# Two wide compares for left rows, folds of gathered rows in eight steps, and re-placed pieces in a GNN and FFN kernel

## The chip, the cores and the metric

The kernel runs on one core of one Trainium2 chip. The metric is the device time of one execution in microseconds (us). Before the change it is 604.02 us, the median of 3 runs (603.57 to 604.32).

## The reference, cut to what is computed

```
x = x + gnn(adj, layernorm(x))        # x: 8 x 1024 x 128, adj: 8 x 1024 x 1024 of 0 and 1
x = x + ffn(layernorm(x))
# gnn: each node takes its first 25 neighbours (lowest column numbers), the maximum of
# their features per channel; at most 25 neighbours: the maximum with 0 as well
agg = X[idx].max(axis=2);  out = relu(concat([X, agg]) @ W + b)
# ffn: in 128 -> 256, two layers (a shared expert and the one of 16 that the batch's route names,
# plus the residual, relu), out 256 -> 128
```

## The kernel before, in words

**Stages.** There are 8 batches. The program runs through 10 stages s of 44 positions p (`positions()`, line 412). In stage s every engine does pieces of three batches: it prepares batch s (masks of the adjacency, ranks of the edges, normalised rows), it takes the neighbour maximum of batch s-1, and it runs the layers of batch s-2. Each engine has its own instruction stream, written out by tables of positions (lines 103 to 165): within an engine the order is fixed by the position at which a piece stands, and inside one position by the order of the calls in that engine's loop. Engines wait for each other by semaphores only. A table entry that moves without passing another piece of the same engine leaves that engine's stream as it was.

**Neighbour maximum of the low-numbered edges.** `TURNS` lists 24 turns for each batch. For 22 of them an engine makes a one-hot matrix (which source row is the r-th neighbour of each node), on ACT, POOL or DVE (`ACT_HOT`, `POOL_HOT`, `DVE_HOT`), four or five turns ahead. PE multiplies it with the two-part rows `xsplit` into one of two accumulators `slot_ps` (line 982), and DVE folds the result into `acc` by a maximum (`fold`, line 1226). PE's turn n waits until DVE has folded turn n-2 (`wait_folded_turn`).

**Left rows.** Nodes whose edges exceed the table `CAPS` are listed, at most 128 for each batch, and their adjacency rows are fetched by POOL (`left_rows`, line 705, writing `left_adj`, which lies in `h0`). ACT makes a mask of them, SP transposes it (`left_at`, line 581), and the turn `ORDERED` gives PE's ranks of these edges in `slot_ps`. DVE's `keep_left` (line 1245) compares each of 8 blocks of 128 columns with its threshold `least` and multiplies with `down`; a max instruction gives the next 8 neighbours, and two small instructions turn them into `left_idx`. POOL then gathers 7 rows by `left_idx` (line 722), DVE folds them to `left_max`, ACT and POOL split that in two parts (`left_split`, lines 880 and 729), and PE's last turn, `LEFT`, spreads it over the nodes. The turn LEFT of a batch ends its list of turns, and the next batch's turn 0 follows.

**Hub rows.** The first 128 nodes of each batch have many neighbours. DVE finds their 25 by max and match-replace (`top_piece`), POOL gathers 25 rows into `gath` by indirect DMA (line 686; the places of the 25 are in `GATHER_AT`, beginning late in stage s and ending in the middle of stage s+1), and DVE folds them in two halves of two pieces each (`reduce_half`, line 1380, placed by `REDUCE_AT`): the first 13 rows end in `half_max`, the other 12 and `half_max` in `hub`. Each step of these folds ends with a drain, in which DVE waits for its own result.

**POOL's stream.** Beside the gathers POOL makes 5 one-hot matrices for each batch (lines 702 and 697), `zero_rows`, and `split` (line 674), the low part of `xsplit`, at `SPLIT_AT` 27.

**SP's stream.** SP issues the loads, the transposes of masks and, in stage 2, the first load of each expert's folded weights into `wst` (`load_expert`, line 522, from position `FIRST_W_AT` on); in later stages these loads follow the layer that frees the buffer. Line 514 loads `xs`, line 581 transposes the left mask. In stage 1 the 34 weight matrices are transposed on PE, folded on DVE and stored.

Of the kernel before, what the change touches and what calls it, by code (L numbers as in the profile page):

```python
# [15 lines left out]
P = 128  # L16
# [32 lines left out]
    (6, 1), (2, 2), (0, 1), (1, 1), (1, 3), (2, 1), (1, 2), (5, 2), (0, 3), (0, 2), (5, 1), (7, 2), (3, 1),  # L49
    ORDERED, (0, 5), (2, 3), (4, 2), (7, 1), (0, 4), (3, 2), (3, 3), (4, 1), (6, 2), LEFT]  # L50
# [9 lines left out]
ACT_HOT = [0, 4, 5, 6, 7, 10, 17, 19, 20, 21, 22]  # L60
# [12 lines left out]
def gnn_ffn_program(nc, x, adj, gnn_W, gnn_b, route_id, Wi, bi, Wr, br, Ws, bs, Wo, bo, out):  # L73
# [32 lines left out]
    NORM_AT = [2, 6]  # L106
# [4 lines left out]
    RANK_PE = [[10, 14, 18, 22, 22, 23, 23, 24], [17, 20, 22, 24, 27, 30, 37, 38]]  # L111
    RANK_ACT = [[19, 19, 22, 27, 27, 27, 30, 32], [17, 21, 24, 26, 27, 30, 37, 39]]
    TOP_AT = [[5, 7, 8, 14, 15, 21, 22, 24], [12, 12, 12, 15, 17, 18, 21, 26]]
    ROWS_AT = [24, 30]
    ADJ_NEXT_AT = [13, 28]
    REDUCE_AT = [[7, 10, 31, 35], [13, 28, 35, 35]]
# [13 lines left out]
    LAYER_ACT = [[17, 17, 22, 22, 25, 25, 26, 27], [27, 29, 29, 32, 34, 35, 36, 39]]  # L130
# [4 lines left out]
    GATHER_AT = [[12, 22, 25, 25, 28, 32, 32, 33, 34, 43, 44, 47, 47, 52, 54, 58, 59, 60, 60, 62, 62, 62, 62, 62,  # L135
        65], [34, 34, 34, 38, 38, 38, 43, 45, 45, 48, 50, 52, 52, 54, 54, 54, 56, 61, 62, 66, 70, 70, 71, 71, 73]]
    FIRST_W_AT = 11
    TOTALS_AT = 37
    COUNT_AT = 43
# [4 lines left out]
    FIND_AT = 8  # L144
# [7 lines left out]
    LEFT_LO_AT = 40  # L152
    ROUTE_AT = 25
    PICK_AT = 30
    ZERO_AT = 24
    SETUP_AT = 11
    FIRST_AT = 11
# [20 lines left out]
    with ExitStack() as ctx:  # L178
# [82 lines left out]
        gath = sb("gath", [P, TOPK, C])  # L261
        score = sb("score", [P, HUBS, N], F16)
        half_max = sb("half_max", [P, C])
# [9 lines left out]
        left_score = h0[:, :, :].rearrange("p t c -> p (t c)")  # L273
        left_adj = left_score.bitcast(I32)
# [928 lines left out]
        def _(dve):  # L1203
            def step(ins):
                dve.drain()
# [39 lines left out]
            def keep_left(b):  # L1245

                n = b * NT + Q_ORDERED
                dve.wait_ge(s_slot, n + 1)
                if b > 0:
                    dve.wait_ge(s_h0T, 2 * b)  # L1250
                for jt in range(NG):
                    part = left_score[:, jt * P:(jt + 1) * P]
                    ins = dve.scalar_tensor_tensor(out=part, in0=slot_ps[n % 2][:, jt * P:(jt + 1) * P],
                                                   scalar=least[:, jt:jt + 1],
                                                   in1=down[:, jt * P:(jt + 1) * P], op0=ALU.is_gt, op1=ALU.mult)
                ins.then_inc(s_max, 1)
                dve.drain()
                step(dve.max(left_top[:, :], left_score[:, :]))
                step(dve.scalar_tensor_tensor(out=left_spread[:, :], in0=left_top[:, :], scalar=0.0,
                                              in1=lane[:, 0:1].to_broadcast([P, 8]), op0=ALU.is_equal, op1=ALU.mult))  # L1260
                dve.scalar_tensor_tensor(out=left_idx[:, :], in0=left_spread[:, :], scalar=base[:, 0:1],  # L1261
                                         in1=left_top[:, :], op0=ALU.add, op1=ALU.subtract).then_inc(s_leftidx, 1)
# [117 lines left out]
            def reduce_half(b, h, part, piece):  # L1380

                n = b * HUBS + h + 1
                if part == 0 and piece == 0:
                    dve.wait_ge(s_gathA, 16 * HALF * n)
                    dve.tensor_tensor(gath[:, 0:6, :], gath[:, 0:6, :], gath[:, 6:12, :], ALU.max
                                      ).then_inc(s_six, 1)
                elif part == 0:
                    dve.wait_ge(s_six, 2 * n - 1)
                    larger(gath[:, 0:3, :], gath[:, 0:3, :], gath[:, 3:6, :])
                    larger(gath[:, 0, :], gath[:, 0, :], gath[:, 1, :])  # L1390
                    larger(gath[:, 0, :], gath[:, 0, :], gath[:, 2, :])
                    larger(half_max[:, :], gath[:, 0, :], gath[:, 12, :]).then_inc(s_redA, 1)
                elif piece == 0:
                    dve.wait_ge(s_gathB, 16 * (TOPK - HALF) * n)
                    dve.tensor_tensor(gath[:, 13:19, :], gath[:, 13:19, :], gath[:, 19:25, :], ALU.max
                                      ).then_inc(s_six, 1)
                else:
                    dve.wait_ge(s_six, 2 * n)
                    larger(gath[:, 13:16, :], gath[:, 13:16, :], gath[:, 16:19, :])
                    larger(gath[:, 13, :], gath[:, 13, :], gath[:, 14, :])  # L1400
                    larger(gath[:, 13, :], gath[:, 13, :], gath[:, 15, :])
                    if b > 0:
                        dve.wait_ge(s_nT, 3 * b)
                    dve.scalar_tensor_tensor(out=hub[:, h, :], in0=gath[:, 13, :], scalar=floor[:, b % 2, h:h + 1],
                                             in1=half_max[:, :], op0=ALU.max, op1=ALU.max).then_inc(s_hub, 1)
# [162 lines left out]
            def tile_again(t, b, one, dma):  # L1568
# [14 lines left out]
                step(dve.tensor_reduce(half_max[:, :], gath[:, :, :].rearrange("p k c -> p c k"), AX_X, ALU.max))  # L1583
                step(dve.tensor_scalar(hub[:, 0, :], half_max[:, :], floor[:, 0, 0:1], None, ALU.max
# [44 lines left out]
```

## Time and profile before

| | |
|---|---|
| median of 3 runs | 604.02 us |
| the profiled execution, its own time | 604.72 us |
| its span, first to last instruction | 603.0 us |
| mean granted TensorE clock | 0.915 of full speed |
| busy: PE, DVE, ACT, POOL | 82%, 84%, 69%, 67% |

How to read it: times are counted from the span's start. Busy means executing; waits for semaphores, drains and the issue of instructions are not in it. In a timeline each line is an instruction or a run of like ones, with start, duration and, in brackets, the idle time of the engine before it with what ended it. PE is TensorE, DVE VectorE, ACT ScalarE, POOL GpSimd, SP the queue that issues most DMAs. L1253 is line 1253 of the kernel.

### The profile page before, as it was taken

To read this page: it belongs to the slowest core of one execution; us is meant where nothing else is said; L and a number is where in the kernel's file an instruction comes from. 1 tells how busy PE (TensorE), PEld (TensorE's weight loads), DVE (VectorE), ACT (ScalarE), POOL (GpSimd) and SP (SyncE) were. 2 spreads that over 40 slices of the span, in tenths; PEclk is the share of its full clock that TensorE was granted. 3 is DMA by queue.
4 is the path that set the end of the run, shared out by engine and by line. 5 is a ranking of instruction groups with operands and counts; after the bars stand their busy time and mean duration, and the time that the engine had idled before them with its cause. 6 is when DMAs were issued, how large, how long until landed. Compare 5 with 4: busy or idle time off the path is not lost.

```text
span 603.0 us, 10787 instructions
## 1 busy us (share of the span) xinstructions
PE 492.9 (82%) x3059; PEld 396.8 (66%) x3060; DVE 504.0 (84%) x991; ACT 415.6 (69%) x801; POOL 406.5 (67%) x380
## 2 busy tenths in 40 slices
PE   2636676697899799979997889889997999799695
PEld 1225455375687668866886578668774978589484
DVE  3889997998898899989998999899999998777401
ACT  5662523468786898689968896799679975673261
POOL 4368653677878887888788768877897789774000
PEclk9558677988999899999999999979998999899798
DMA  9889998978997979696969786969797843285041
GB/s 302 287 242 281 297 294 281 379 172 225 278 331 218 256 177 326 207 277 163 345 178 277 162 274 222 259 200 260 256 251 177 232 144 103 70 215 175 2 140 42
DMA packets 136520, 135.33 MB, mean 224 GB/s; under 512 B 69851, under 2 KB 101764, under 8 KB 136452
## 3 DMA queue, kind: packets, MB, share of 16 engines
q1 hardware_dynamic: 120900, 101.76, 60.2%
q0 software_dynamic: 10240, 23.61, 14.2%
q10 hardware_dynamic: 5312, 9.18, 4.3%
q8 instruction: 27, 0.44, 0.3%
q14 instruction: 41, 0.34, 0.2%
HBM read 101.62 MB, written 17.83 MB: 198 GB/s over the span
## 4 chain that ended last, share of the span: by engine, by line
PE 42%; DVE 22%; issue 12%; POOL 10%; ACT 4%; SPq 4%; DVEq 4%; DMA 1%; POOLq 0%; ACTq 0%
PE slot_ps L982 14%; PE ffn_ps L1070 7%; DVE acc L1236 6%; POOL gath L686 4%; PE ffn_ps L1079 4%; PE ffn_ps L1038 3%; PE ffn_ps L1039 2%; PE ffn_ps L1019 2%; PE ffn_ps L1158 2%; DVE top L1356 2%; PE ffn_ps L951 1%; POOL xnT L722 1%; PE ffn_ps L1055 1%; DMA wst<-folded_weights 1%; PE prep_ps L1098 1%
## 5 line engine op out<-in xcount | busy, mean ns | idle before, releaser
L686 POOL DMA_INDIRECT gath<-feature_table,idx x200 | 201.3, 1007 | 58.6 <-issue 55.6
L982 PE MATMUL slot_ps<-onehot,xsplit 128*128 128x512 f32 (+2 forms) x672 | 194.8, 415 | 39.4 <-DVE acc L1236 39.0
L1236 DVE TENSOR_TENSOR acc<-slot_ps,acc 128x896 f32<-128x896 f32 (+2 forms) x168 | 172.4, 1026 | 11.8 <-PE slot_ps L982 7.8
L982 PEld LDWEIGHTS slot_ps<-onehot,xsplit 128*128 128x128 f32 x672 | 124.6, 208 | 62.4 <-issue 51.6
L1070 PE MATMUL ffn_ps<-hT,wst 128*128 128x128 f32 x1024 | 132.7, 277 | 4.4 <-DMA wst<-folded_weights 3.4
L1070 PEld LDWEIGHTS ffn_ps<-hT,wst 128*128 128x128 f32 x1024 | 126.9, 191 | 11.7 <-DMA wst<-folded_weights 4.3
L809 ACT ACTIVATE hT<-ffn_ps,tile_bias 128x128 f32<-128x128 f32 x256 | 79.5, 367 | 32.9 <-PE ffn_ps L1070 31.6
L820 ACT ACTIVATE rank<-prep_ps 128x448 bf16<-128x448 f32 x120 | 59.2, 546 | 37.7 <-PE prep_ps L1098 29.1
L702 POOL TENSOR_SCALAR onehot<-rank,ranks 128x896 fp32r<-128x896 bf16 x32 | 81.4, 2546 | 1.8 <-PE slot_ps L982 1.1
L722 POOL DMA_INDIRECT xnT<-feature_table,left_idx x56 | 56.2, 1004 | 33.2 <-DVE left_idx L1261 19.0
L903 ACT ACTIVATE mask<-adj_sb 128x1024 bf16<-128x1024 uint32 x56 | 57.4, 1045 | 8.0 <-issue 5.1
L849 ACT ACTIVATE away<-rank,ranks 128x896 bf16<-128x896 bf16 (+1 forms) x48 | 46.3, 965 | 8.2 <-DVE wst L1468 6.4
L865 ACT ACTIVATE onehot<-away 128x896 fp32r<-128x896 bf16 (+1 forms) x48 | 42.1, 878 | 11.0 <-DVE wst L1466 9.8
L1158 PE MATMUL ffn_ps<-ident,hT 128*128 128x128 f32 x136 | 28.0, 346 | 25.1 <-DVE wst L1468 22.3
L1098 PE MATMUL prep_ps<-at,before 128*128 128x448 bf16 x128 | 39.5, 387 | 5.7 <-ACT rank L820 2.6
L860 ACT ACTIVATE onehot<-rank,ranks 128x896 fp32r<-128x896 bf16 x40 | 41.5, 1038 | 2.4 <-DVE wst L1468 1.6
L1158 PEld LDWEIGHTS ffn_ps<-ident,hT 128*128 128x128 f32 x136 | 19.5, 177 | 35.3 <-issue 34.8
L1356 DVE MAX8 top<-score 128x8 f32<-128x1024 f16 x32 | 39.0, 1220 | 0.9
L1223 DVE TENSOR_SCALAR onehot<-rank,ranks 128x896 fp32r<-128x896 bf16 (+2 forms) x56 | 37.5, 670 | 0.0
L1079 PE MATMUL ffn_ps<-woT,hT 128*128 128x128 f32 x256 | 32.8, 281 | 0.0
L1055 PE MATMUL ffn_ps<-xnT,wiT 128*128 128x512 f32 x64 | 32.2, 631 | 0.0
L1079 PEld LDWEIGHTS ffn_ps<-woT,hT 128*128 128x128 f32 x256 | 29.8, 191 | 3.6 <-issue 3.6
(172 smaller groups left out, 719.2 us busy)
## 6 DMA issues: line engine op xcount, KB each, us to landing
adj_sb<-in_adj_dram SPq DMA_DIRECT2D x64, 512.0 KB, 6.2
wst<-folded_weights SPq DMA_DIRECT2D x128, 256.0 KB, 3.6
folded_weights<-wst ACTq DMA_DIRECT2D x34, 256.0 KB, 5.7
hT<-in_L_ffn_Wr_dram SPq DMA_DIRECT2D x26, 256.0 KB, 7.4
xs<-in_x_dram SPq DMA_DIRECT2D x8, 512.0 KB
feature_table<-xn SPq DMA_DIRECT2D x8, 512.0 KB, 4.8
out_dram<-h SPq DMA_DIRECT2D x16, 256.0 KB, 3.2
gath<-feature_table,idx POOLq DMA_INDIRECT x200
```

Of the source, the lines that this page charges most:

```text
L686: pool.indirect_dma_start(gath[:, j, :], None, tables[b], bass.IndirectOffsetOnAxis(ap=idx[:, b % 2, 0, j:j + 1], axis=0)).then_inc(signal ...
L702: pool.tensor_scalar(onehot[:, unit(n), 0:wide * P], rank[:, b % 2, g, 0:wide * P], ranks[:, r - 1:r], None, ALU.is_equal).then_inc(s_pool ...
L722: pool.indirect_dma_start(left_gath[:, j, :], None, tables[b], bass.IndirectOffsetOnAxis(ap=left_idx[:, j:j + 1], axis=0)).then_inc(s_left ...
L809: ins = act.activation(hT[:, 1 - l, j, i, :], ffn_ps[(i + 1) % 2][:, j * P:(j + 1) * P], ACT.Relu, bias=tile_bias[:, j, l * T + k * IT + i ...
L820: act.activation(rank[:, s % 2, jt, c * CW:(c + 1) * CW], prep_f[c][:, 0:CW], ACT.Copy, bias=float(NONE)).then_inc(s_q, 1 if s > 0 else 2)
L903: act.activation(mask[:, n % MASKS, :], adj_sb[:, q % 4, :].bitcast(U32), ACT.Sign).then_inc(s_mask, 1)
L982: mm = pe.matmul(slot_ps[n % 2][:, c0:c1], rows, onehot[:, unit(n), c0:c1], start=(part == 0), stop=(part == PARTS - 1))
L1070: mm = pe.matmul(ffn_ps[(i + 1) % 2][:, j * P:(j + 1) * P], wst[:, i, c0:c0 + P], hT[:, l, kc, i, :], start=(kc == 0), stop=(kc == HC - 1))
L1079: mm = pe.matmul(o, hT[:, 0, kc, i, :], woT[:, kc, :], start=False, stop=(i % 4 == 3 and kc == HC - 1))
L1158: mm = pe.transpose(ffn_ps[bank(("weight", m))][:, (kc * HC + hc) * P:(kc * HC + hc + 1) * P], w_in[m % NIN][:, hc, kc * P:(kc + 1) * P], ...
L1236: dve.tensor_tensor(acc[:, 0:cols], slot_ps[n % 2][:, 0:cols], acc[:, 0:cols], ALU.max).then_inc(s_max, 1)
L1356: ins = dve.max(top[:, h, 8 * r:8 * r + 8], score[:, h, :])
```

## The change

It has four parts. (1) `keep_left` makes the 8 compare-and-multiply instructions into two over all 1024 columns: a compare of the PSUM result with the thresholds, broadcast, that writes 0 or 1 in 16 bits, and a product of that with `down`, 16 bits in and out; the max then reads 16-bit values. (2) The two folds of gathered rows lose one step each: `gath` gets a 26th place, which takes over from `half_max`. (3) Turns (6, 1), (2, 2), (1, 3) trade places, so that turn 0's one-hot is DVE's and turn 1's ACT's; (3, 2) and (3, 3) swap. (4) Places in the tables move.

```
 TURNS = [
-    (6, 1), (2, 2), (0, 1), (1, 1), (1, 3), (2, 1), (1, 2), (5, 2), (0, 3), (0, 2), (5, 1), (7, 2), (3, 1),
-    ORDERED, (0, 5), (2, 3), (4, 2), (7, 1), (0, 4), (3, 2), (3, 3), (4, 1), (6, 2), LEFT]
+    (2, 2), (1, 3), (0, 1), (1, 1), (6, 1), (2, 1), (1, 2), (5, 2), (0, 3), (0, 2), (5, 1), (7, 2), (3, 1),
+    ORDERED, (0, 5), (2, 3), (4, 2), (7, 1), (0, 4), (3, 3), (3, 2), (4, 1), (6, 2), LEFT]
-ACT_HOT = [0, 4, 5, 6, 7, 10, 17, 19, 20, 21, 22]
+ACT_HOT = [1, 4, 5, 6, 7, 10, 17, 19, 20, 21, 22]
-    NORM_AT = [2, 6]
+    NORM_AT = [0, 6]
-    RANK_PE = [[10, 14, 18, 22, 22, 23, 23, 24], [17, 20, 22, 24, 27, 30, 37, 38]]
-    RANK_ACT = [[19, 19, 22, 27, 27, 27, 30, 32], [17, 21, 24, 26, 27, 30, 37, 39]]
-    TOP_AT = [[5, 7, 8, 14, 15, 21, 22, 24], [12, 12, 12, 15, 17, 18, 21, 26]]
+    RANK_PE = [[10, 14, 18, 22, 22, 23, 23, 24], [18, 20, 22, 25, 27, 30, 37, 38]]
+    RANK_ACT = [[19, 19, 21, 27, 27, 27, 30, 32], [17, 21, 24, 26, 27, 31, 37, 39]]
+    TOP_AT = [[5, 7, 8, 14, 15, 21, 22, 24], [12, 12, 13, 15, 17, 18, 21, 26]]
-    ADJ_NEXT_AT = [13, 28]
-    REDUCE_AT = [[7, 10, 31, 35], [13, 28, 35, 35]]
+    ADJ_NEXT_AT = [16, 28]
+    REDUCE_AT = [[8, 10, 31, 35], [18, 29, 36, 37]]
-    LAYER_ACT = [[17, 17, 22, 22, 25, 25, 26, 27], [27, 29, 29, 32, 34, 35, 36, 39]]
+    LAYER_ACT = [[17, 17, 22, 22, 25, 25, 26, 27], [27, 29, 30, 32, 34, 35, 36, 39]]
-    GATHER_AT = [[12, 22, 25, 25, 28, 32, 32, 33, 34, 43, 44, 47, 47, 52, 54, 58, 59, 60, 60, 62, 62, 62, 62, 62,
-        65], [34, 34, 34, 38, 38, 38, 43, 45, 45, 48, 50, 52, 52, 54, 54, 54, 56, 61, 62, 66, 70, 70, 71, 71, 73]]
-    FIRST_W_AT = 11
+    GATHER_AT = [[13, 23, 26, 26, 29, 33, 33, 33, 35, 44, 45, 48, 48, 53, 55, 59, 60, 61, 61, 63, 63, 63, 63, 63,
+        66], [34, 34, 34, 38, 38, 38, 43, 45, 45, 48, 49, 52, 52, 54, 54, 54, 56, 61, 62, 66, 67, 67, 68, 68, 70]]
+    FIRST_W_AT = 8
-    COUNT_AT = 43
+    COUNT_AT = 42
-    FIND_AT = 8
+    FIND_AT = 6
-    LEFT_LO_AT = 40
+    LEFT_LO_AT = 41
-    ZERO_AT = 24
+    ZERO_AT = 22
-    FIRST_AT = 11
+    FIRST_AT = 8
-        gath = sb("gath", [P, TOPK, C])
+        gath = sb("gath", [P, TOPK + 1, C])
-        half_max = sb("half_max", [P, C])
+        left_hit, left_score = (h0_flat.bitcast(F16)[:, i * N:(i + 1) * N] for i in range(2))
@@ keep_left
-                for jt in range(NG):
-                    part = left_score[:, jt * P:(jt + 1) * P]
-                    ins = dve.scalar_tensor_tensor(out=part, in0=slot_ps[n % 2][:, jt * P:(jt + 1) * P],
-                                                   scalar=least[:, jt:jt + 1],
-                                                   in1=down[:, jt * P:(jt + 1) * P], op0=ALU.is_gt, op1=ALU.mult)
-                ins.then_inc(s_max, 1)
-                dve.drain()
-                step(dve.max(left_top[:, :], left_score[:, :]))
+                step(dve.tensor_tensor(left_hit.rearrange("p (j c) -> p j c", c=P),
+                                       slot_ps[n % 2][:, :].rearrange("p (j c) -> p j c", c=P),
+                                       least[:, :].unsqueeze(2).to_broadcast([P, NG, P]), ALU.is_gt).then_inc(s_max, 1))
+                step(dve.tensor_tensor(left_score, left_hit, down[:, :], ALU.mult))
+                step(dve.max(left_top[:, :], left_score))
@@ reduce_half, first half
-                    dve.tensor_tensor(gath[:, 0:6, :], gath[:, 0:6, :], gath[:, 6:12, :], ALU.max
+                    dve.tensor_tensor(gath[:, 0:6, :], gath[:, 0:6, :], gath[:, 7:13, :], ALU.max
-                    larger(gath[:, 0:3, :], gath[:, 0:3, :], gath[:, 3:6, :])
-                    larger(gath[:, 0, :], gath[:, 0, :], gath[:, 1, :])
-                    larger(gath[:, 0, :], gath[:, 0, :], gath[:, 2, :])
-                    larger(half_max[:, :], gath[:, 0, :], gath[:, 12, :]).then_inc(s_redA, 1)
+                    larger(gath[:, 0:3, :], gath[:, 0:3, :], gath[:, 4:7, :])
+                    larger(gath[:, 0:2, :], gath[:, 0:2, :], gath[:, 2:4, :])
+                    larger(gath[:, TOPK, :], gath[:, 0, :], gath[:, 1, :]).then_inc(s_redA, 1)
@@ reduce_half, second half
-                    larger(gath[:, 13, :], gath[:, 13, :], gath[:, 14, :])
-                    larger(gath[:, 13, :], gath[:, 13, :], gath[:, 15, :])
+                    larger(gath[:, 13:15, :], gath[:, 13:15, :], gath[:, 15:TOPK + 1:TOPK - 15, :])
```

## Rows read from the trace of the kernel before

**Rows 1.** Busy time by stretch; first the stretch and its length, DVE stands third.
```profile
43.90:123.78 79.88, 53.84 (x258) 39.50 (x257) 73.16 (x141) 28.36 (x44) 48.05 (x42) 0.78 1.00 300
123.78:189.01 65.23, 56.56 (x359) 46.30 (x358) 57.67 (x111) 52.51 (x103) 50.59 (x42) 0.96 0.88 252
...
312.18:375.42 63.24, 55.55 (x357) 45.70 (x357) 58.75 (x111) 51.79 (x102) 49.08 (x42) 0.97 0.87 235
...
437.60:499.03 61.43, 55.52 (x357) 45.63 (x357) 56.76 (x105) 51.79 (x102) 49.76 (x42) 0.97 0.76 198
```

**Rows 2.** PE's timeline, the product LEFT with which stage 7 begins.
```profile
437.60 1.08 PE L982 MATMUL slot_ps<-onehot,left_split 128*128 128x512 f32 x4 [0.58 <-POOL left_split L729]
```

**Rows 3.** DVE's timeline in stage 7, keep_left and left_max.
```profile
474.92 2.15 DVE L1253 SCALAR_TENSOR_TENSOR h<-slot_ps,least,down 128x128 f32<-128x128 f32 x8
477.16 1.23 DVE L1258 MAX8 left_top<-h 128x8 f32<-128x1024 f32 x1
...
478.71 0.23 DVE L1261 SCALAR_TENSOR_TENSOR left_idx<-left_spread,base,left_top 128x8 int32<-128x8 f32 x1
...
496.94 0.29 DVE L1376 TENSOR_TENSOR left_max<-xnT 128x128 f32<-128x128 f32 x1
```

**Rows 4.** POOL's timeline in stage 7.
```profile
465.01 2.54 POOL L702 TENSOR_SCALAR onehot<-rank,ranks 128x896 fp32r<-128x896 bf16 x1
...
472.01 2.38 POOL L674 TENSOR_TENSOR xsplit<-xn,xsplit 128x1024 fp32r<-128x1024 f32 x1
...
479.21 1.15 POOL L722 DMA_INDIRECT xnT<-feature_table,left_idx  x1 [1.19 <-DVE left_idx L1261]
...
498.52 0.46 POOL L729 TENSOR_TENSOR left_split<-left_max,left_split 128x128 fp32r<-128x128 f32 x1
```

**Rows 5.** Groups of DVE by shape: after the count, busy us, mean ns.
```profile
L1348 DVE SCALAR_TENSOR_TENSOR score<-adj_sb,down 128x1024 f16<-128x1024 int32 x8 | 9.7, 1211 | 0.0
L1376 DVE TENSOR_TENSOR gath<-gath 128x128 f32<-128x128 f32 x32 | 9.4, 295 | 2.7 <-issue 0.4
...
L1276 DVE TENSOR_TENSOR left_at<-number,prep_ps 128x896 bf16<-128x896 f16 x8 | 8.7, 1088 | 0.6
...
L1536 DVE COPY at<-ffn_ps 128x1024 bf16<-128x1024 bf16 x7 | 4.7, 690 | 2.3 <-PE ffn_ps L1140 2.3
...
L1376 DVE TENSOR_TENSOR xnT<-xnT 128x256 f32<-128x256 f32 x8 | 3.4, 427 | 0.6
```

**Rows 6.** Timeline of all engines in stage 5, POOL's and DVE's lines that meet.
```profile
338.08 2.44 DVE L1385 TENSOR_TENSOR gath<-gath 128x768 f32<-128x768 f32 x1
...
338.69 2.54 POOL L702 TENSOR_SCALAR onehot<-rank,ranks 128x896 fp32r<-128x896 bf16 x1
```

**Rows 7.** Line 1385: all eight, with min, median and max ns.
```profile
L1385 DVE TENSOR_TENSOR gath<-gath x8: 943/948/2440, 63.2 to 521.0; 128x768 f32<-128x768 f32 x8
```

**Rows 8.** PE's timeline in stage 2, layer products that waited for weights.
```profile
153.60 1.16 PE L1070 MATMUL ffn_ps<-hT,wst 128*128 128x128 f32 x8 [0.61 <-DMA wst<-folded_weights]
...
161.62 1.16 PE L1070 MATMUL ffn_ps<-hT,wst 128*128 128x128 f32 x8 [1.80 <-DMA wst<-folded_weights]
...
162.99 0.61 PE L961 MATMUL slot_ps<-raised,left_at 128*128 128x128 bf16 x8
```

**Rows 9.** SP's timeline in stage 2: first expert loads, the left transpose.
```profile
149.83 3.65 SPq L522 DMA_DIRECT2D wst<-folded_weights  x4
...
154.07 3.07 SPq L581 DMA_TRANSPOSE left_at<-mask  x1
```

**Rows 10.** PE's timeline in stage 8, a turn that waited for a fold.
```profile
542.45 1.06 PE L982 MATMUL slot_ps<-onehot,xsplit 128*128 128x512 f32 x4 [0.69 <-DVE acc L1236]
```

**Rows 11.** DVE's timeline in stage 7, a one-hot beside POOL's.
```profile
467.19 0.65 DVE L1223 TENSOR_SCALAR onehot<-rank,ranks 128x512 fp32r<-128x512 bf16 x1
```

**Rows 12.** DVE's timeline in stage 2, line 1371.
```profile
176.68 0.25 DVE L1371 SCALAR_TENSOR_TENSOR idx<-spread,base,top 128x25 int32<-128x25 f32 x1
```

**Rows 13.** POOL's timeline in stage 2, its one-hot for the turn LEFT.
```profile
175.49 2.54 POOL L697 TENSOR_SCALAR onehot<-down,node_from 128x896 fp32r<-128x896 f16 x1
```

More of the change, by code:

```diff
@@ L272, in gnn_ffn_program @@
         y = h0
-        left_score = h0[:, :, :].rearrange("p t c -> p (t c)")
-        left_adj = left_score.bitcast(I32)
+        h0_flat = h0[:, :, :].rearrange("p t c -> p (t c)")
+        left_adj = h0_flat.bitcast(I32)
+        left_hit, left_score = (h0_flat.bitcast(F16)[:, i * N:(i + 1) * N] for i in range(2))
         left_gath = xnT[:, 0:LISTED, :]
@@ L1404, in reduce_half @@
                     dve.scalar_tensor_tensor(out=hub[:, h, :], in0=gath[:, 13, :], scalar=floor[:, b % 2, h:h + 1],
-                                             in1=half_max[:, :], op0=ALU.max, op1=ALU.max).then_inc(s_hub, 1)
+                                             in1=gath[:, 14, :], op0=ALU.max, op1=ALU.max).then_inc(s_hub, 1)
             def split_biases():
@@ L1582, in tile_again @@
                 dve.wait_ge(r_gath, gathered)
-                step(dve.tensor_reduce(half_max[:, :], gath[:, :, :].rearrange("p k c -> p c k"), AX_X, ALU.max))
-                step(dve.tensor_scalar(hub[:, 0, :], half_max[:, :], floor[:, 0, 0:1], None, ALU.max
+                step(dve.tensor_reduce(gath[:, TOPK, :], gath[:, 0:TOPK, :].rearrange("p k c -> p c k"), AX_X, ALU.max))
+                step(dve.tensor_scalar(hub[:, 0, :], gath[:, TOPK, :], floor[:, 0, 0:1], None, ALU.max
                                        ).then_inc(r_hub, 1))
```

## The prediction

> **What bounds the kernel now.** I read the stretches first. From one product LEFT to the next is one stage; its length is the number that the change must shorten [rows 1]. Stage 7, 61.43 us, stands for the usual ones; stage 2 takes 65.23 us, stage 5 63.24 us. DVE executes for 57 us of stage 7 and drains after many short instructions, so its line has hardly a hole; in stage 1 it executes for 73.16 of 79.88 us. That alone would say: DVE is the bound, and each us taken from it is a us won. The second view, the timeline, says otherwise for most stages.
>
> Follow stage 7 backwards from its end. LEFT begins at 437.60 us [rows 2] and again at 499.03 us, the end of the last stretch [rows 1]. What released it is POOL's `left_split` at 498.52 us, and POOL had worked without a hole since 479.21 us, when its first gather by `left_idx` began after 1.19 us of waiting for DVE [rows 4]. DVE finished `left_idx` at 478.71 + 0.23 = 478.94 us. So a stage is two pieces in a row: **DVE from LEFT to `left_idx`**, 478.94 - 437.60 = 41.34 us, and **POOL from there to LEFT**, 0.27 us of release, 19.31 us of gathers and one-hot, 0.51 us to PE's start. They add up to the 61.43 us. DVE's `left_max` ended at 496.94 + 0.29 = 497.23 us [rows 3], 1.29 us before POOL's `left_split` began: DVE's work behind `left_idx` is covered by POOL in this stage. What the change saves there counts only beyond that cover.
>
> **The compare of left rows.** Before, eight instructions take from 474.92 us to the max at 477.16 us, 2.24 us with their drain [rows 3]. The drain itself is the gap of 477.16 - 477.07 = 0.09 us. The new compare reads PSUM and a broadcast over 1024 columns. Nearest is line 1276, the same kind on 896 columns in 1088 ns [rows 5]; 1.09 x 1024/896 = 1.24 us. The product with 16 bits on all three sides has no row. The bounds are 1.21 us, line 1348 with 1024 columns and 32-bit input, and 0.69 us, line 1536, a copy of 1024 16-bit columns [rows 5]. I take 0.69, since the copy shares with it that every operand is 16 bits wide. Sum 1.24 + 0.09 + 0.69 + 0.09 = 2.11 us, a gain of 0.13 us; with 1.21 us it is 2.63 us, a loss of 0.39 us. The max reads as many columns as before: nothing. PSUM is released after 1.24 in place of 2.15 us; PE is busy with layers there, so I price that at nothing.
>
> **The folds.** In each half, two steps of 128 columns (295 ns and a drain of 0.08 us each, 0.75 us) become one of 256 (427 ns [rows 5] and a drain, 0.51 us): 0.24 us for each half, 0.48 us for a stage. The rest has the same columns. Except in stage 1 both stand behind `left_idx` or end there, so POOL's cover hides them: priced at 0, and 0.48 us where the cover is gone.
>
> **Moved pieces.** The first fold piece (line 1385) goes from position 13 to 18. In stage 5 it was in flight when POOL's one-hot began, and took 2.44 us in place of 0.95 [rows 6, 7]; both stand ahead of `left_idx`. Moved, it meets no POOL compute there: gain 2.44 - 0.95 = 1.49 us, once. Its second piece goes behind turn 16's fold, which frees PE earlier; in stage 8, where PE is the end of the chain, PE waited 0.69 us for that fold [rows 10]: gain 0.7 us.
>
> `FIRST_W_AT` 11 to 8 acts in stage 2 alone. PE waited 0.61 + 1.80 = 2.41 us for expert weights [rows 8], because SP issued four of eight loads, then `xs`, then a transpose of 3.07 us, then the rest [rows 9]. Now seven go ahead. At 3.65/4 = 0.91 us and its register work each load costs SP 1.1 us; one falls into SP's wait for a mask, so the left transpose starts 2 x 1.1 = 2.2 us later, at 156.3 us. PE used its result at 162.99 us, 8.9 us after it began; how early it had landed no row shows. Bounds: nothing won (it lands only 8.9 us after) and 2.41 us. I take 1.7 us, nearer to the upper end, as PE was held by weights until 161.62 us and not by the transpose.
>
> The gathers at 70 to 73 move to 67 to 70, ahead of `split`. POOL's count of pieces between LEFT's start and end is the same, so its two pieces keep their length; what moves is `xsplit`, from 472.01 us by three gathers in stage 7; one costs POOL (19.31 - 2.54)/13 = 1.29 us (13 gathers and a one-hot of the length of line 702 fill the 19.31 us), so it begins near 475.9 us. Beside it stands the rival below. `zero_rows` goes before one gather. PE's sum over listed nodes goes ahead of one turn; the count goes ahead of the last fold and fills DVE's wait for LEFT, after which DVE waits for turn 0 anyway: 0. The trade of turns keeps all widths at 896 columns and the number of one-hots on each engine: 0, covered by ACT's idle time before `left_split`. `FIRST_AT`, `ADJ_NEXT_AT` and `LEFT_LO_AT` pass no other piece on their engine, so nothing moves; `NORM_AT` only trades places with a copy in stage 0, while ACT is busy with masks. The small moves of ranks, top pieces and one layer piece pass no more than one turn each: 0, bounded by half a drained step, +-0.2 us a stage.
>
> **The sum.** Stage 1, DVE without cover: 0.13 + 0.48 = 0.61. Stage 2: 1.7 + 0.13. Stages 3 to 7: 5 x 0.13 = 0.65, and 1.49 in stage 5. Stage 8: 0.7. After LEFT of stage 8 nothing changes. Together 5.3 us. The profiled execution took 604.72 us (span 603.0, the rest around it) and would take 599.4; it lies 0.7 us above the median, so I forecast 604.0 - 5.3 = 598.7 us.
>
> **Rivals.**
> A, slower: **the 16-bit product waits for `xsplit`.** It reads two tensors in SBUF, and with the reorder `xsplit` begins near 475.9 us, just ahead of the product's start at 474.92 + 1.24 + 0.09 = 476.25 us. If it is held until `xsplit`'s 2.38 us are over, it waits 475.9 + 2.38 - 476.25 = 2.0 us, ahead of `left_idx`, in stages 2 to 7: 6 x 2.0 = 12 us, 604.0 - 5.3 + 12 = 610.7 us. It decides from 5.3/6 = 0.9 us a stage. For it: line 1385's 1.49 us [rows 6], and a DVE one-hot of 0.65 us that ended at 467.84 us, just after POOL's had at 467.55 [rows 4, 11]. Against it: line 1371, with SBUF inputs alone, ran in 0.25 us in the middle of POOL's one-hot [rows 12, 13]. The stall seems to strike what is in flight when POOL begins, and `xsplit` should begin during the compare, which reads PSUM; the margin is 0.3 us.
> The Trainium skill, "SBUF — State Buffer", section "SBUF: two separate sides", says that a DVE instruction with two SBUF inputs and a GpSimd instruction that reads SBUF exclude each other, whoever starts first. By that rule rival A holds and the time is about 611 us; rows 12 and 13 disagree with it, rows 6 and 7 are of its kind.
> B: **the 16-bit product is no faster**, 1.21 us: 8 x 0.52 = 4.2 us lost, 602.9 us. For: line 1276, with two inputs, takes 1.2 ns a column, though one of its inputs is 32 bits wide. Against: the copy.
> C: **the odd stages stay odd**: stage 2 keeps its wait, a new meeting of DVE and POOL takes the place of stage 5's. 5.3 - 1.7 - 1.49 = 2.1 us, 601.9 us. For: such meetings depend on phase, and every piece shifts.
> D: **DVE bounds each stage to its end**: 8 x 0.61 + 2.41 + 1.49 + 0.7 = 9.5 us, 594.5 us. For: DVE's full line. Against: stage 7's cover of 1.29 us.
>
> **How the numbers follow.** Forecast 0.46, A 0.15, B 0.11, C 0.18, D 0.10. About 0.2%, 1.2 us, is what a measurement of this kernel can tell from no change. Faster by more: forecast, D, two thirds of C, a third of B: 0.46 + 0.10 + 0.12 + 0.04 = 0.72. Same: the rest of B and C, 0.13. Slower: A, 0.15. The range takes in D and the forecast, B and C, and leaves out A and parts of the tails: 594.5 to 603.5 us.
>
> **What would show it.** Right: two instructions of 1.24 and 0.69 us in `keep_left`; stage 2 near 63.4 us without waits for weights; stage 5 near 61.6; the others shorter by 0.1 to 0.2; POOL without a hole from `left_idx` to `left_split`. Wrong: a product well over 0.7 us while POOL's `xsplit` runs (A), 1.2 us everywhere (B), a stretched fold or `idx` in a new place (C), stages near 60.8 with POOL waiting ahead of `left_split` (D).

## The result and the profile after

The changed kernel takes 610.34 us (median of 8 runs, 606.15 to 611.68) against 604.17 us of the kernel before beside it: ratio 1.0078, 95% interval 1.0046 to 1.011. It is **slower**, clear of noise though by less than 2%; the forecast was 598.7 us, faster. (The ratio is taken over the fast runs and is not the quotient of the two medians, 1.010.) The profiled execution took 609.71 us, its span 608.0 us, 5.0 us more than before.

Where the 5.0 us are is read from the stretches first, cut at the products LEFT as before [rows 1]. Busy time by stretch of the changed kernel; DVE stands third, the granted clock after the brackets:

```profile
43.90:123.26 79.36, 54.29 (x258) 39.69 (x257) 71.77 (x133) 29.21 (x45) 49.78 (x42) 0.78 1.02 300
123.26:187.21 63.95, 56.61 (x358) 46.59 (x358) 57.91 (x103) 51.84 (x103) 48.86 (x42) 0.95 0.93 257
187.21:249.49 62.28, 56.10 (x359) 45.87 (x358) 57.98 (x104) 51.29 (x103) 49.01 (x42) 0.97 0.87 238
249.49:312.74 63.25, 57.04 (x358) 46.92 (x357) 58.88 (x105) 51.36 (x102) 49.20 (x42) 0.95 0.84 235
312.74:374.89 62.15, 56.29 (x357) 45.93 (x358) 57.36 (x103) 51.45 (x103) 48.79 (x42) 0.97 0.84 239
374.89:437.66 62.77, 55.99 (x359) 45.84 (x358) 58.18 (x104) 51.30 (x103) 48.43 (x42) 0.97 0.85 236
437.66:501.06 63.40, 56.63 (x359) 46.64 (x358) 58.39 (x99) 50.14 (x100) 49.36 (x42) 0.95 0.75 196
501.06:558.75 57.69, 54.26 (x341) 46.77 (x342) 43.61 (x76) 32.65 (x67) 39.91 (x33) 0.91 0.47 133
558.75:608.00 49.25, 36.04 (x235) 29.94 (x234) 10.77 (x37) 17.16 (x46) 0.00 (x0) 0.89 0.23 67
```

The end of stage 1 comes 0.52 us earlier and stage 2 is 1.28 us shorter, as meant. Stages 3 to 7 together are 3.83 us longer, stage 8 1.45 us, the rest behind it 1.5 us. Stage 7 grew most, from 61.43 to 63.40 us. Its `keep_left` on DVE's timeline answers to [rows 3], and POOL's `xsplit` and first left gather to [rows 4]:

```profile
475.66 1.21 DVE L1251 TENSOR_TENSOR h<-slot_ps,least 128x1024 f16<-128x1024 f32 x1
476.97 1.89 DVE L1254 TENSOR_TENSOR h<-h,down 128x1024 f16<-128x1024 f16 x1
478.93 1.23 DVE L1255 MAX8 left_top<-h 128x8 f32<-128x1024 f16 x1
...
480.48 0.23 DVE L1258 SCALAR_TENSOR_TENSOR left_idx<-left_spread,base,left_top 128x8 int32<-128x8 f32 x1
...
475.92 2.38 POOL L674 TENSOR_TENSOR xsplit<-xn,xsplit 128x1024 fp32r<-128x1024 f32 x1
480.99 1.16 POOL L722 DMA_INDIRECT xnT<-feature_table,left_idx  x1 [2.69 <-DVE left_idx L1258]
```

In this stage `xsplit` began at 475.92 us, where the prediction put it (475.9). The product began 1.05 us later, as it did in stages 3 to 6 too, and took 1.89 us, to 0.56 us behind the end of `xsplit`. POOL then waited 2.69 us for `left_idx`, before it was 1.19 us. All eight products, with min, median and max in ns, beside the first fold piece:

```profile
L1254 DVE TENSOR_TENSOR h<-h,down x8: 692/1878/1898, 93.5 to 539.2; 128x1024 f16<-128x1024 f16 x8
...
L1382 DVE TENSOR_TENSOR gath<-gath x8: 939/941/951, 65.5 to 533.3; 128x768 f32<-128x768 f32 x8
```

Alone, the product costs 0.69 us, just as priced; in stages 3 to 7 it costs 1.19 us more, 5 x 1.19 = 6.0 us in the piece of the stage that nothing covers. In stage 2 `xsplit` ended at 164.07 us and the product began at 164.23 us, so they missed each other. The fold that met POOL in stage 5 [rows 6, 7] meets it no more.

Two more things in this trace cost time. In stages 2, 4 and 7 a one-hot of DVE now stands beside POOL's and takes 1.32 to 1.35 us; in stage 4 it was 0.48 us and in stage 7 0.65 us [rows 11], so there the compare begins 0.68 us later after LEFT. And at the head of stage 8 PE waited 2.06 us for LEFT's operand and then ran the next products at about half speed. PE's timeline there, and two stretches with the granted clock:

```profile
501.06 1.22 PE L982 MATMUL slot_ps<-onehot,left_split 128*128 128x512 f32 x4 [2.06 <-POOL left_split L729]
502.08 3.51 PE L1019 MATMUL ffn_ps<-identr,xsplit 128*128 128x128 f32 x16
505.38 3.29 PE L982 MATMUL slot_ps<-onehot,xsplit 128*128 128x512 f32 x8
...
501.06:503.06 2.00, 2.00 (x10) 0.70 0.99 242
503.06:507.06 4.00, 4.00 (x17) 0.50 0.47 152
```

The named parts of stages 3 to 7 are 5 x (1.19 - 0.13) for the compares, 0.84 + 0.68 for the one-hots of stages 4 and 7 and -1.49 for stage 5's fold, 5.3 us; the stages grew by 3.83. Of the other 1.5 us, 0.9 us was won behind `left_idx`, mostly in stages 5 and 6 (0.47 us each); which rows won it I did not find.

### The profile page after: what moved, and what is told of

It reads as the page before. It is cut to its first block and busy times, and to the rows that moved or that the text cites. A ratio compares the mean times of both kernels' runs of the same rounds, so it can differ in the third digit from the quotient of the medians.

```text
span 608.0 us, 10715 instructions
## 1 busy us (share of the span) xinstructions
PE 501.4 (82%) x3059; PEld 403.8 (66%) x3060; DVE 504.3 (83%) x927; ACT 413.0 (68%) x801; POOL 404.8 (67%) x380
## 5 line engine op out<-in xcount | busy, mean ns | idle before, releaser
L982 PE MATMUL slot_ps<-onehot,xsplit 128*128 128x512 f32 (+2 forms) x672 | 197.4, 420 | 36.2 <-DVE acc L1236 35.3
L1236 DVE TENSOR_TENSOR acc<-slot_ps,acc 128x896 f32<-128x896 f32 (+1 forms) x168 | 172.6, 1027 | 12.0 <-PE slot_ps L982 8.2
L982 PEld LDWEIGHTS slot_ps<-onehot,xsplit 128*128 128x128 f32 x672 | 126.7, 210 | 60.6 <-issue 45.9
L1223 DVE TENSOR_SCALAR onehot<-rank,ranks 128x896 fp32r<-128x896 bf16 (+2 forms) x56 | 39.9, 713 | 0.2 <-ACT rank L820 0.2
```

The source lines that it names most:

```text
L982: mm = pe.matmul(slot_ps[n % 2][:, c0:c1], rows, onehot[:, unit(n), c0:c1], start=(part == 0), stop=(part == PARTS - 1))
L1236: dve.tensor_tensor(acc[:, 0:cols], slot_ps[n % 2][:, 0:cols], acc[:, 0:cols], ALU.max).then_inc(s_max, 1)
```

## The experiments

My theory T: the product, with both operands in SBUF, is held while POOL's `xsplit` runs, and the three gathers that the change puts ahead of `xsplit` bring the two together. The rivals: the other new places, the turn order or the wide steps cost the time by themselves (S, P), or TensorE's clock does (K). Ratios are to the kernel before on the same chip, whose median was 605.0 to 606.3 us there.

**1. The gathers alone put back**, in the changed kernel:

```diff
-    GATHER_AT[1] = [..., 62, 66, 67, 67, 68, 68, 70]
+    GATHER_AT[1] = [..., 62, 66, 70, 70, 71, 71, 73]
```

> The changed kernel with the last five gathers at 70, 70, 71, 71, 73 again, so that POOL issues xsplit ahead of three gathers, as before the change. Theory T (the 16-bit product is held by xsplit, 1.19 us in each of stages 3 to 7): the product takes 0.69 us in all eight stages, and 5 x 1.19 = 6.0 us come off the 610.3 us: about 604.3 us, with 1 to 2 us more or less where other meetings move. Rival S (the other new places or the turn order cost the time, the product's stall is covered): 610 us, though the product is short. Rival K (TensorE's lower granted clock in stages 8 and 9 costs the time by itself, some 4.5 us): 605 to 606 us only if that is gone too, else 608 or more.

Measured: 615.65 us, ratio 1.0166 (1.0138 to 1.0194), another 5 us slower: the time that I expected was missed by 11 us. DVE's timeline in stage 7 and POOL's `xsplit`:

```profile
478.02 3.46 DVE L1382 TENSOR_TENSOR gath<-gath 128x768 f32<-128x768 f32 x1
...
485.89 0.69 DVE L1254 TENSOR_TENSOR h<-h,down 128x1024 f16<-128x1024 f16 x1
...
478.28 2.37 POOL L674 TENSOR_TENSOR xsplit<-xn,xsplit 128x1024 fp32r<-128x1024 f32 x1
```

The product is 0.69 us in all eight stages, as T says. But the fold piece, which the same change moved from position 13 to 18, now stands where `xsplit` goes back to: 3.44 to 3.46 us in place of 0.95 in six stages, 6 x 2.5 = 15 us. Against the changed kernel stages 3 to 7 are 6.9 us longer together, and 5 x (2.5 - 1.19) = 6.6 us of that are these two instructions. So T's mechanism holds and strikes another instruction. The move of the gathers is what takes `xsplit` off the fold, and onto the product.

**2. The eight narrow compares of before**, in the changed kernel:

```diff
-                step(dve.tensor_tensor(left_hit..., is_gt).then_inc(s_max, 1))
-                step(dve.tensor_tensor(left_score, left_hit, down[:, :], ALU.mult))
+                for jt in range(NG):
+                    ... dve.scalar_tensor_tensor(out=part, in0=slot_ps..., scalar=least..., in1=down...)
```

> The changed kernel with the eight narrow compares of before, everything else kept, so xsplit runs beside them at the same place as in the changed kernel. Theory T (only the 16-bit product with both inputs in SBUF is held by xsplit): the eight compares, which read PSUM, keep 2.15 us in all, 2.24 with the drain, against 1.21 + 0.09 + 1.88 + 0.09 = 3.27 us in stages 3 to 7 of the changed kernel; 5 x 1.03 - 3 x 0.13 = 4.8 us off: about 605.5 us. Rival N (any DVE work with an input in SBUF waits for xsplit): the eight compares stretch by 1 to 2 us too, 609 to 612 us. Rival S (the other places cost the time): 610 us with unstretched compares.

Measured: 603.64 us, ratio 0.9967 (0.9945 to 0.9989). `xsplit` stands beside the eight compares in stage 7, and they keep their 2.15 us:

```profile
472.76 2.15 DVE L1252 SCALAR_TENSOR_TENSOR h<-slot_ps,least,down 128x128 f32<-128x128 f32 x8
...
473.03 2.38 POOL L673 TENSOR_TENSOR xsplit<-xn,xsplit 128x1024 fp32r<-128x1024 f32 x1
```

Rivals N and S fall: everything else of the change is in this kernel and it is faster than before. The wide compare has to be in it for the loss.

**3. The wide compare alone**, and **4. with the late gathers**, both in the kernel before; 4 has the last pair of lines too:

```diff
-                for jt in range(NG):
-                    ... dve.scalar_tensor_tensor(out=part, in0=slot_ps..., scalar=least..., in1=down...)
+                step(dve.tensor_tensor(left_hit..., is_gt).then_inc(s_max, 1))
+                step(dve.tensor_tensor(left_score, left_hit, down[:, :], ALU.mult))
...
-    GATHER_AT[1] = [..., 62, 66, 70, 70, 71, 71, 73]
+    GATHER_AT[1] = [..., 62, 66, 67, 67, 68, 68, 70]
```

> The kernel before with the wide compare alone; xsplit stays ahead of three gathers. Theory T: product 0.69 us everywhere, 8 x 0.13 = 1.0 us off: 603.1 us, within what can be told from no change. Rival P (the two wide steps cost more than the eight narrow ones wherever they stand): at least 608 us with a product over 1.2 us.

> The kernel before with the wide compare and with the last five gathers at 67, 67, 68, 68, 70, nothing else of the change. Theory T: the product is stretched to about 1.9 us or more in stages 2 to 7, 5 or 6 x 1.2 us: 608 to 611 us. Rival S (the other places, folds or turns cost the time): 603 us, as with the wide compare alone. If the product is stretched and the time still 603 to 604 us, the stall is covered.

Measured: 603.59 us, ratio 0.997 (0.9944 to 0.9996), for the compare alone, and 616.93 us, 1.0171 (1.0142 to 1.0201), for the two. Rival P falls by the first. The second is slower by more than T said. `xsplit` began nearer to the product's start and held it longer: 1.87 us more than alone in stages 3 to 6 and 1.16 in stage 7, 8.6 us. Another 2.5 us lies behind `left_idx` in stages 3 and 7 (against 3), and I did not follow its cause. Stage 6 of it:

```profile
420.29 2.56 DVE L1255 TENSOR_TENSOR h<-h,down 128x1024 f16<-128x1024 f16 x1
...
419.93 2.37 POOL L675 TENSOR_TENSOR xsplit<-xn,xsplit 128x1024 fp32r<-128x1024 f32 x1
```

The product ends at 422.85, again 0.55 us behind `xsplit`: 0.13 us of it run, then it stands until `xsplit` is over, then the rest runs.

**5. The late gathers alone**, in the kernel before: the last pair of lines of that diff and nothing else.

> The kernel before with the last five gathers at 67, 67, 68, 68, 70 and nothing else, so the eight narrow compares now stand beside xsplit. Theory T: they read PSUM and are not held; POOL's count of pieces is the same: no change from before to within 1.2 us, against 616.9 us with the wide compare added. Rival G (the later xsplit itself costs, by POOL's order or by other meetings): 608 us or more.

Measured: 606.59 us, ratio 1.0006 (0.9985 to 1.0026). With 3, 4 and 5 the four corners are there: compare -0.3%, gathers 0, both +1.7%. Neither edit is slow; the pair is.

**6. The form of the product**, in the changed kernel, the operands the same:

```diff
-                step(dve.tensor_tensor(left_score, left_hit, down[:, :], ALU.mult))
+                step(dve.scalar_tensor_tensor(out=left_score, in0=left_hit, scalar=1.0, in1=down[:, :],
+                                              op0=ALU.mult, op1=ALU.mult))
```

> The changed kernel with the 16-bit product written as a scalar-tensor-tensor instruction (hit times 1 times down), the same operands in SBUF and xsplit at the same place. Rival F (the form decides: a tensor-tensor instruction is held, a scalar-tensor-tensor one is not): 1.21 us in all eight stages, so 5 x 0.67 us saved and 3 x 0.52 us lost: 608.5 us. Rival O (two operands in SBUF decide, whatever the form): about 2.4 us in stages 3 to 7, 610.3 + 5 x 0.5 + 3 x 0.52 = 614 us.

Measured: 615.49 us, ratio 1.0133 (1.0102 to 1.0164). Stage 7 of it:

```profile
483.44 2.43 DVE L1254 SCALAR_TENSOR_TENSOR h<-h,down 128x1024 f16<-128x1024 f16 x1
...
482.40 2.38 POOL L674 TENSOR_TENSOR xsplit<-xn,xsplit 128x1024 fp32r<-128x1024 f32 x1
```

This form takes 1.22 us alone and 2.41 to 2.43 us beside `xsplit`: 1.19 us more, what the other form loses too. So the form doesn't decide (rival O, not F). Compares that take one operand from PSUM go free (2); the product with both in SBUF is held in either form. That the place of the operands decides is read from different instructions side by side; no run moves one operand alone.

**7. One gather ahead of `xsplit`, 8. two gathers, 9. gathers and fold both back**, each in the changed kernel (one added line for each):

```diff
-    GATHER_AT[1] = [..., 62, 66, 67, 67, 68, 68, 70]
+    GATHER_AT[1] = [..., 62, 66, 67, 67, 68, 71, 73]
+    GATHER_AT[1] = [..., 62, 66, 67, 67, 68, 68, 73]
+    GATHER_AT[1] = [..., 62, 66, 70, 70, 71, 71, 73];  REDUCE_AT[1] = [13, 29, 36, 37]
```

> The changed kernel with the last five gathers at 67, 67, 68, 71, 73: one gather runs ahead of xsplit in place of three, so that xsplit should fill the gap between the first fold piece (ends near 221.3 us in stage 3 of the changed kernel) and the product (starts at 225.7 us): about 222.1 to 224.5 us. Theory T: fold 0.95 us and product 0.69 us in all stages, the only way to have both; 5 x 1.19 = 6.0 us off the changed kernel: 604.3 us, and down to 602 us, since with narrow compares in this order of DVE 603.6 us were measured and the wide ones are 0.13 us a stage shorter. Rival S (the other places cost the rest of the time): 606 us or more with both unstretched. If either is stretched in a stage, 1 to 2.5 us for each.

> The changed kernel with the last five gathers at 67, 67, 68, 68, 73: two gathers ahead of xsplit, one less than the change, one more than the version at 602.4 us. xsplit should end within 0.1 us of the product's start. Theory T1 (the product is held only while xsplit runs and ends 0.56 us after it at the latest): 0.69 to 0.8 us, about 602.5 us. Rival T2 (a meeting costs its 1.2 us however short it is): about 1.9 us in the stages where they touch, 606 us or more.

> The changed kernel with the last five gathers back at 70, 70, 71, 71, 73 and the first fold piece back from position 18 to 13, so that both stand where they stood before the change. Theory T (the two moves belong together; either alone puts xsplit beside a fold or beside the product): the fold takes 0.95 us and the product 0.69 us again, against 3.44 us for the fold with the gathers alone moved back (615.7 us): 602 to 604 us. The fold now ends close to the start of POOL's one-hot (213.6 us in stage 3 of the changed kernel); where they meet, as in stage 5 of the kernel before, 1.5 us more for each. Rival S (something else in the moved gathers' order costs): 608 us or more with both unstretched.

Measured: 602.38 us, ratio 0.9915 (0.9889 to 0.9942), with one; 601.76 us, 0.9926 (0.9902 to 0.9951), with two; 601.93 us, 0.992 (0.9886 to 0.9953), with both back. All three have the fold at 0.94 to 0.95 and the product at 0.69 us in every stage. DVE and POOL in stage 7 with two gathers ahead:

```profile
467.92 0.94 DVE L1382 TENSOR_TENSOR gath<-gath 128x768 f32<-128x768 f32 x1
...
473.27 0.69 DVE L1254 TENSOR_TENSOR h<-h,down 128x1024 f16<-128x1024 f16 x1
...
470.97 2.37 POOL L674 TENSOR_TENSOR xsplit<-xn,xsplit 128x1024 fp32r<-128x1024 f32 x1
```

`xsplit` ends at 473.34 us, 0.07 us after the product's start, and costs it nothing: a meeting costs what is left of `xsplit`, less the 0.13 us of the product that run ahead, not a fixed price (T1, not T2). One gather in 25 is the difference between 1.0078 and 0.9926. Stages 4, 6 and 7 are 61.35, 61.47 and 61.00 us here, and the heads of stages 8 and 9 run at the full clock, so in stage 8 rival K's slow clock came with the late `left_idx` and is not a cause of its own: PE waits 0.49 us for LEFT there in place of 2.06, and the two groups that took 3.51 and 3.29 us take 1.90 and 1.85 us:

```profile
495.69 1.08 PE L982 MATMUL slot_ps<-onehot,left_split 128*128 128x512 f32 x4 [0.49 <-POOL left_split L729]
496.60 1.90 PE L1019 MATMUL ffn_ps<-identr,xsplit 128*128 128x128 f32 x16
498.34 1.85 PE L982 MATMUL slot_ps<-onehot,xsplit 128*128 128x512 f32 x8
```

**10. Folds and early weights alone**, and **11. the turns alone**, both in the kernel before; 10 has the change's eight fold steps and the first pair of lines, 11 the rest:

```diff
-    FIRST_W_AT = 11
+    FIRST_W_AT = 8
...
-    (6, 1), (2, 2), (0, 1), (1, 1), (1, 3), ... (3, 2), (3, 3), (4, 1), (6, 2), LEFT]
+    (2, 2), (1, 3), (0, 1), (1, 1), (6, 1), ... (3, 3), (3, 2), (4, 1), (6, 2), LEFT]
-ACT_HOT = [0, 4, 5, ...]
+ACT_HOT = [1, 4, 5, ...]
```

> The kernel before with the folds in eight steps and the expert weights from position 8, nothing else. By the prediction's terms: stage 1 shorter by 0.48 us, stage 2 by 1.7 us, the rest as before: 2.2 us off the kernel before run beside it. Rival C (odd stages stay odd): stage 2's waits for weights go, and a meeting of DVE and POOL takes their place: no more than 0.5 us off.

> The kernel before with the new order of the turns and ACT's one-hot of turn 0 given to turn 1, nothing else. By the prediction's price for it, zero: the time of the kernel before to within 1.2 us. Rival S (the new order costs by itself, in the head of a stage, where turn 0 is now (2, 2)): 1.5 us or more, up or down.

Measured: 603.48 us, ratio 0.995 (0.9924 to 0.9975), and 607.34 us, 1.0008 (0.9972 to 1.0044). The turns cost nothing that can be told, as priced; but the interval reaches 0.44%, 2.7 us, so this run by itself doesn't exclude rival S's 1.5 us. Folds and weights win about what was priced, by the runs. The profile of 10 can't show where, since its execution, 605.73 us, is the third longest of twelve: stage 1 ends at 123.10 us, 0.68 us before [rows 1], but stage 2 lasts 66.47 us, no less than before the edit. Stage 2 of the changed kernel shows why: PE's waits, SP's timeline and PE's line, against [rows 8, 9]:

```profile
PE slot_ps L961 <- DMA left_at<-mask: 2.9, 1, 2.9
...
148.45 5.86 SPq L522 DMA_DIRECT2D wst<-folded_weights  x6
154.35 0.43 SPq L514 DMA_DIRECT2D xs<-in_x_dram  x1
154.88 3.32 SPq L581 DMA_TRANSPOSE left_at<-mask  x1
...
162.26 0.62 PE L961 MATMUL slot_ps<-raised,left_at 128*128 128x128 bf16 x8 [2.86 <-DMA left_at<-mask]
```

The waits for weights (0.61 and 1.80 us) are gone, and 2.86 us for the transposed left list stand in their place. `left_idx` ends 43.89 us after LEFT in both kernels: in this piece of the stage the move won nothing. Stage 2 lasted 64.68 to 68.06 us in five profiles with the weights at 11, 63.95 to 66.47 us in eight with them at 8 (means 66.4 and 65.6): the ranges overlap, and no single profile gives the move's worth.

**12. The weights from position 4**, in the kernel with two gathers ahead:

```diff
-    FIRST_W_AT = 8
+    FIRST_W_AT = 4
```

> The version at 601.8 us (two gathers ahead of xsplit) with the expert weights of stage 2 from position 4 in place of 8, so that all eight loads go ahead of the left transpose with time to spare. Theory Q (the move from 11 to 8 did not remove stage 2's wait but handed it on: PE waited 2.9 to 3.8 us for left_at in place of 2.4 us for weights, because the transpose now follows six loads on SP): with the loads spread over SP's idle time the wait for left_at falls under 1.5 us and left_idx comes 2 us earlier, 42.4 in place of 44.4 us after LEFT; 1 to 2 us off: 600 to 601 us. Rival M (the transpose is late by its mask, which ACT writes at 151.5 to 152.5 us, or by the DMA engines, not by SP's order): the wait stays at 2.5 us or more and the time at 601.8 us.

Measured: **598.57 us, ratio 0.9897** (0.987 to 0.9925), the fastest of all, though its interval overlaps those of 7 to 9; in the profiles the span is 3.4 us shorter than in 8, and so is stage 2. SP's timeline, PE's line, and the stretch of stage 2:

```profile
136.90 1.48 SPq L522 DMA_DIRECT2D wst<-folded_weights  x2
...
141.13 1.45 SPq L522 DMA_DIRECT2D wst<-folded_weights  x2
...
145.21 0.34 SPq L522 DMA_DIRECT2D wst<-folded_weights  x1
...
148.20 2.54 SPq L522 DMA_DIRECT2D wst<-folded_weights  x3
150.78 0.43 SPq L514 DMA_DIRECT2D xs<-in_x_dram  x1
153.13 1.26 SPq L581 DMA_TRANSPOSE left_at<-mask  x1
...
158.82 0.61 PE L961 MATMUL slot_ps<-raised,left_at 128*128 128x128 bf16 x8
...
122.08:184.55 62.47, 56.93 (x357) 46.52 (x358) 57.80 (x103) 52.11 (x103) 49.24 (x42) 0.95 0.96 263
```

Five of the eight loads now leave between SP's mask transposes. The left transpose starts only 0.57 us earlier after LEFT than in the changed kernel (31.05 in place of 31.62 us), but holds SP for 1.26 in place of 3.32 us, and PE uses its result 36.7 us after LEFT in place of 39.0, waiting neither for weights nor for the list. So it was less the transpose's place than the loads just ahead of it that made it late; whether they act through SP's order or through the load on the DMA engines, this run does not separate. `left_idx` ends 42.41 us after LEFT, as theory Q had it, and stage 2 takes 62.47 us in place of 65.90 with two gathers alone.

## Why the prediction was wrong

**The step that failed** is the gathers' paragraph of the sum: "Beside it stands the rival below", with `xsplit`'s meeting priced at zero and rival A at a chance of 0.15. The place of `xsplit` was right to 0.02 us in stage 7 and to 0.1 us in stage 4; in stages 3, 5 and 6 it came 0.7 to 0.9 us sooner after LEFT. The judgement on what happens there was wrong: the meeting cost 1.19 us in each of five stages, by the very sign that the prediction gave for rival A. It rested on [rows 12, 13], a 25-column instruction that ran in the middle of POOL's one-hot, and on the thought that only what is in flight when POOL begins is struck. Both fail. The product began 1.05 us into `xsplit` and was held. [Rows 11] spoke against the thought already: that one-hot of DVE, 0.48 us alone, began 2.18 us into POOL's and was stretched all the same. And the trace of before showed 25-column instructions struck, line 1366 in the same one-hot as [rows 12, 13] and line 1371 itself in stage 6 (and in stage 7, 1.43 us):

```profile
175.41 1.13 DVE L1366 SCALAR_TENSOR_TENSOR spread<-top,lane 128x25 f32<-128x25 f32 x1
...
424.82 1.69 DVE L1371 SCALAR_TENSOR_TENSOR idx<-spread,base,top 128x25 int32<-128x25 f32 x1
```

Unmet, line 1366 takes 0.18 us and line 1371 0.25 us. All that were stretched ended 1.05 to 1.08 us after POOL's one-hot began; [rows 12] began 1.19 us after. So the row that I leaned on only shows that this POOL instruction, of another kind than `xsplit`, ends its hold on them early. [Rows 6, 7], a fold with two SBUF inputs, were the nearer kin, and there stood 1.49 us.

The Trainium skill, "SBUF — State Buffer", section "SBUF: two separate sides", had the case right: two SBUF inputs beside a GpSimd instruction that reads SBUF. The traces agree for `xsplit` (1.19, 1.87 and 2.5 us in the changed kernel and in experiments 4 and 1). They do not bear out "whoever starts first": by the recorded starts the fold of experiment 1 began 0.26 us before `xsplit` and was held until its end all the same. Line 1371 in stage 6 above began 0.63 us before POOL's one-hot and was stretched too, so the recorded starts may not tell which was first.

**Rival A's own working** gave 610.7 us, close to 610.3, but not by its terms: it said 6 stages x 2.0 us, and 5 x 1.19 were measured, since `xsplit` had run for 1.05 us when the product began, not for 0.35 us as thought, and missed it in stage 2. In stages 4 and 7 the product came 0.6 to 0.7 us late, behind a stretched one-hot; in 3, 5 and 6 `xsplit` came early. That the total agrees is luck. By the profiles the span is 10.3 us longer than forecast: 6.0 by the products, 1.5 by the two one-hots, 2.2 in stage 8, where the half-speed head took PE 3.0 us longer, 1.5 behind it, 0.6 in stages 1 and 2, less the 1.5 us that I could not trace. Of these rival A had the products alone.

**What was right.** The prices 1.24 and 0.69 us (1.21 and 0.69). The turns and the moved places at zero by themselves (2, 5 and, less sharply, 11). Stage 5's fold, 0.94 us in place of 2.44. Stage 8's fold wait of 0.69 us [rows 10], gone in the changed kernel. And the sum: without the one meeting the change wins 0.74 to 0.85% (7, 8, 9), against 5.3/604 = 0.88% forecast. Its terms are not confirmed one by one by that. Forecast were 0.61 us less in stage 1, 1.83 in stage 2, 2.14 in stages 3 to 7 and 0.7 in stage 8; the profile of 8 has 1.5 less, 0.67 more, 2.5 less and 1.2 less. Stage 1's 0.52 us in the changed kernel is near its 0.61, but stage 1 ends anywhere from 122.08 to 124.05 us in the fourteen profiles, and at 122.66 us in 5, which has neither the folds nor the compare.

**What was mis-sized** beside it: stage 2's 1.7 us. The prediction named the transpose as what is late next and then took a value near its upper end because PE "was held by weights"; ahead of `left_idx` it was 0 (the transpose began 1.3 us later after LEFT than before, where 2.2 was thought, and that was enough), and the 1.28 us of the changed kernel came behind it. There DVE had waited 0.94 us for PE's layer products just ahead of `left_max`, and in the changed kernel it does not.

## What to carry to other kernels

Before a reorder is priced, lay the long two-operand SBUF instructions of DVE and GpSimd side by side in time: here each that came to stand beside `xsplit` lost nearly all that was left of it, and moving either away could push it onto a third. When an edit replaces instructions that read PSUM by one that reads SBUF twice, it makes a new such instruction, and here its price was 0.69 us only where GpSimd was not computing beside it. And a wait that goes is worth what the next one leaves: here SP's order handed PE's wait from the weights to the list, until both had gone ahead.

## What the runs showed of the hardware beyond that

Instructions of DVE with an input in PSUM ran beside `xsplit` without loss. In experiments 2 and 5, 56 narrow compares lay wholly within it and took 0.34 to 0.35 us, in 8 and 12 eleven wide ones took 1.21 to 1.22 us, both as elsewhere. So did 28 match-replace instructions, with one SBUF input, at 1.21 us.

POOL's own one-hot is milder than `xsplit` for two-input 32-bit work, as lines 1366 and 1371 above show; the fold of [rows 6] too ended 1.83 us after that one-hot began, 0.71 us before its end. DVE's one-hots, which read 16 bits and write 32, fared both ways in the changed kernel:

```profile
466.39 1.32 DVE L1223 TENSOR_SCALAR onehot<-rank,ranks 128x512 fp32r<-128x512 bf16 x1
...
464.88 2.55 POOL L702 TENSOR_SCALAR onehot<-rank,ranks 128x896 fp32r<-128x896 bf16 x1
...
81.59 0.48 DVE L1223 TENSOR_SCALAR onehot<-rank,ranks 128x512 fp32r<-128x512 bf16 x1
...
80.65 2.54 POOL L702 TENSOR_SCALAR onehot<-rank,ranks 128x896 fp32r<-128x896 bf16 x1 [1.83 <-PE slot_ps L982]
```

Alone this DVE one-hot takes 0.48 us. In all fourteen profiles those that began 1.3 us or more into POOL's one-hot ended 0.28 us behind it (0.35 us for 640 columns), and those that began 0.8 to 0.95 us into it took their own time. Why, no run shows. It has one wide SBUF input, so two inputs are not the only case.

The hold works the other way as well. In stages 2 to 7 of the changed kernel a gather of POOL that began 0.5 us into the first fold piece took 1.22 to 1.24 us, its neighbour ahead 0.97, and ended 0.82 to 0.83 us behind the fold:

```profile
471.61 0.94 DVE L1382 TENSOR_TENSOR gath<-gath 128x768 f32<-128x768 f32 x1
...
472.15 1.23 POOL L686 DMA_INDIRECT gath<-feature_table,idx  x1 [0.30 <-issue]
```

From the end of that gather `xsplit` is two gathers away, and from the end of the fold the product is a fixed row of DVE's instructions away; that is why it began 1.05 us into `xsplit` in all five stages.

TensorE's granted clock was 0.50, its lower level of 1.2 GHz, at the head of stage 8 in the changed kernel, after PE had waited 2.06 us there, and in experiment 6, after 1.79 us. It stayed at 1.00 in experiments 4 and 5, after 1.55 us, and in 7 to 9, in which `left_idx` was not late. Behind the head of stage 9 it also fell in the changed kernel and in experiments 2, 4, 6 and 10, and in no other profile; what decides it there no run settles.
